# Masked score maxima of a graph attention: three bank-aligned pieces per head in place of four of 800 columns

## The chip, the cores and the metric

The program runs on one core of a Trainium2 chip. The metric is device time in microseconds (us), from the first to the last work of one execution; shown is the median over runs. Within the profile, "span" is the time from the first to the last recorded instruction of one execution.

## The reference

A graph of 3125 nodes with 128 features passes through four layers, each followed by a residual sum and a layer normalisation. The last layer is an attention over the edges. The part that matters here is its softmax maximum, for each destination node and each of 8 heads of 16 features:

```python
q = (feat @ Wq).reshape(N, HEADS, OUT_FEATS)
k = (feat_c @ Wk).reshape(N, HEADS, OUT_FEATS)
e = jnp.einsum('ehd,ehd->eh', k[src], q[dst]) / math.sqrt(OUT_FEATS * HEADS)
m = jax.ops.segment_max(e, dst, num_segments=N)
e_exp = jnp.exp(e - m[dst])
```

The kernel doesn't gather edges. It holds the graph as a dense matrix of edge counts (3200 by 3200, nodes padded to 25 tiles of 128) and computes scores for all pairs of nodes; where there is no edge, a very large number is subtracted before the maximum is taken.

## The kernel before

The program is a chain of stages, each a block of instructions written out by hand for every engine, with semaphores between engines. Nothing plans the order: it is the order in the source. The stages are: sorting and counting the edges, three rounds of aggregation, projection of the heads, `score_maxima` (the stage that is changed), `attend` (exponentials, weights and weighted sums), and the feed-forward part.

In `score_maxima` the outer unit is a tile `i` of 128 destination nodes, 25 in all. For each tile and each of 8 heads, TensorE multiplies the tile's queries (96 rows, 128 nodes) with all 3200 keys, and the result lies in PSUM as 128 partitions by 3200 columns of float32. PSUM has 8 banks of 512 such columns, so the row of one head doesn't fit beside a second one. Before the change the row goes through in `PIECES` = 4 pieces of `W` = 800 columns (`scores`, L729 is the line of the helper `matmul` that issues all of them); each piece is one matmul of 512 columns and one of 288. `buffer(n)` places piece n in one of `BUFFERS` = 3 buffers of two banks each, banks 0 to 5, in turn.

VectorE takes a piece with one fused instruction at L1687: it subtracts the mask `barred` of the same columns from the scores, writes the difference to a scratch (`lowered`, in the room of `mixed`), and takes the maximum along the row, which a second, short instruction of the same line puts into `partial`. After the 32 pieces of a tile a `tensor_reduce` at L1691 joins the four partial maxima of each head.

The mask comes from the edge counts. The counts of a tile are loaded as a column of blocks (SyncE, L1505, two slots), TensorE turns them by multiplying with a unit matrix (`turn`, 7 groups of 4 blocks of 128 columns, the last with one block), and ScalarE turns the counts into 0 or a very large number (L1653, `barred`, two slots). A group lies in one bank; the groups alternate between banks 6 and 7 (`turn_place`). The groups for tile i+1 are issued on TensorE among the scores of tile i, one group after each head's fourth piece, for the first 7 heads.

After each pair of tiles GpSimd splits the maxima into three bfloat16 parts (`put`, L1709 to L1716), TensorE turns them (in bank 7, `put_place`), ScalarE copies them out (L1658), and SyncE stores them and loads them as extra rows of the queries.

The first tile is special: its pieces go in the order of key pieces, all heads of the first 800 keys, then all heads of the next, because the keys still arrive from DRAM (`keys_in`). The semaphore `piece_done` counts VectorE's finished pieces and lets TensorE overwrite a buffer; `scored` counts TensorE's finished pieces. In the steady state a score piece waits for the piece three back, but the first two of a tile for the piece two back, since 32 pieces don't divide by 3 buffers. Both engines run the tiles in hardware loops over pairs of tiles (`Fori`); VectorE's loop body holds two tiles.

Of the kernel before, what the change touches and what calls it, by code (L numbers as in the profile page):

```python
# [16 lines left out]
TP = 128  # L17
# [12 lines left out]
W = 4  # L30
# [697 lines left out]
def matmul(pe, out, lhs_t, rhs, start, stop):  # L728
    return pe.matmul(out, lhs_t, rhs, start=start, stop=stop, skip_group_check=True)  # L729
# [779 lines left out]
def score_maxima(nc, counts_dram, parts_dram, put_dram, parts, queries, keys, maxima, room, eye, column, column_in, kept,  # L1509
                 keys_in, queries_in, put_stored, put_in):  # L1510
    BUFFERS = 3
    W = PIECE
    MASKS = -(-TILES // 4)
    PAIRS = TILES // 2
    ROWS = 2 * HEADS * 3
    with ExitStack() as ctx:
        def sb(name, shape, dt):
# [5 lines left out]
        lowered = room[:, 0:2 * W].rearrange("p (k w) -> p k w", k=2)  # L1523
# [5 lines left out]
        rows = room[0:ROWS, 2 * W:2 * W + PUTS * TP // 2].bitcast(BF16).rearrange("p (t n) -> p t n", n=TP)  # L1529
# [4 lines left out]
        per = HEADS * PIECES  # L1534

        def buffer(n):
            at = n % BUFFERS * 1024
            return psum[0:TP, at:at + W]

        def turn_place(g):  # L1540
            return psum[0:TP, 3072 + (g % 2) * 512:3072 + (g % 2) * 512 + 4 * TP]

        def put_place(tiles):
            return psum[0:tiles * HEADS * 3, 3584:3584 + TP]

        def order(first):

            if first:
                return [(h, c) for c in range(PIECES) for h in range(HEADS)]
            return [(h, c) for h in range(HEADS) for c in range(PIECES)]  # L1550

        block = ctx.enter_context(nc.Block())

# [26 lines left out]
        @block.tensor  # L1580
        def _(pe):
            def turn(i, s, g, first=False):

                if g == 0:
                    pe.wait_ge(column_in[s], (i - s) * 8 + 16)
                if g == 0 and not first:
                    pe.wait_ge(mask_set, i * MASKS)
                if g >= 2:
                    pe.wait_ge(mask_set, i * MASKS + (g - 1))
                for j in range(4 * g, min(4 * g + 4, TILES)):  # L1590
                    ins = matmul(pe, turn_place(g)[:, (j - 4 * g) * TP:(j - 4 * g + 1) * TP],
                                 column[:, s, j, :], eye16[:, :], True, True)
                ins.then_inc(turned, 1)

            def scores(i, next_slot=None, first=False, puts=None):

                for n, (h, c) in enumerate(order(first)):
                    if first and h == 0:
                        pe.wait_ge(keys_in[c], 16 * len(TERMS_K))
                    back = 2 if n < 2 else BUFFERS  # L1600
                    pe.wait_ge(piece_done, i * per + (n + 1 - back + BUFFERS))
                    w = min(W, N - c * W)
                    at = buffer(n)
                    for m in range(0, w, MMW):
                        v = min(MMW, w - m)
                        ins = matmul(pe, at[:, m:m + v], queries[0:KR, h, bass.ds(i * TP, TP)],
                                     keys[0:KR, h, c * W + m:c * W + m + v], True, True)
                    ins.then_inc(scored, 1)
                    g = n // PIECES
                    if next_slot is not None and n % PIECES == PIECES - 1 and g < MASKS:  # L1610
                        if g == 1 and puts is not None:
                            pe.wait_ge(put_copied, puts + 1)
                        turn(i + 1, next_slot, g)

            def put(t, tiles, masks):
                pe.wait_ge(split_set, t + 1)
                pe.wait_ge(mask_set, masks)
                matmul(pe, put_place(tiles), split[:, 0:tiles * HEADS, :].rearrange("p h m -> p (h m)"),
                       eye_bf[:, :], True, True).then_inc(put_turned, 1)

            def of_pair(t):
                scores(t * 2 + 1, 0, puts=t)
                scores(t * 2 + 2, 1)
                put(t, 2, t * 2 * MASKS + (3 * MASKS + 6))
# [12 lines left out]
            scores(TILES - 1)  # L1637
            put(PAIRS - 1, 2, TILES * MASKS)
            pe.wait_ge(put_copied, PAIRS + 1)
            put(PAIRS, 1, TILES * MASKS)  # L1640

        @block.scalar
        def _(act):
            act.sem_inc(put_copied, 1)
            act.wait_ge(big_set, 3)

            def mask(i, s, first=False):
                if not first:
                    act.wait_ge(piece_done, (i - 1) * per + BUFFERS)
                for g in range(MASKS):  # L1650
                    w = (min(4 * g + 4, TILES) - 4 * g) * TP
                    act.wait_ge(turned, i * MASKS + (g + 1))
                    act.activation(barred[:, s, 4 * g * TP:4 * g * TP + w], turn_place(g)[:, 0:w], ACT.Relu,  # L1653
                                   bias=big[:, 0:1], scale=-BIG).then_inc(mask_set, 1)
# [7 lines left out]
            mask(1, 1)  # L1662
            with act.Fori(0, PAIRS - 1) as t:
                mask(t * 2 + 2, 0)
                mask(t * 2 + 3, 1)
                put(t, 2)
            mask(TILES - 1, 0)
            put(PAIRS - 1, 2)
            put(PAIRS, 1)

        @block.vector
        def _(dve):
            dve.tensor_copy(eye16[:, :], eye[:, :]).then_inc(big_set, 1)
            dve.tensor_copy(eye_bf[:, :], eye[:, :]).then_inc(big_set, 1)
# [4 lines left out]
            def largest(i, s, first=False):  # L1679
                dve.wait_ge(reduced, i + 1)  # L1680
                dve.wait_ge(mask_set, (i + 1) * MASKS)
                for n, (h, c) in enumerate(order(first)):
                    w = min(W, N - c * W)
                    dve.wait_ge(piece_done, i * per + (n - 1 + BUFFERS))
                    wait_apart(dve, scored, i * per + (n + 1), passed)
                    at = h * PIECES + c
                    dve.tensor_tensor_reduce(lowered[:, n % 2, 0:w], buffer(n)[:, 0:w], barred[:, s, c * W:c * W + w],  # L1687
                                             1.0, -FMAX, ALU.subtract, ALU.max,
                                             partial[:, s, at:at + 1]).then_inc(piece_done, 1)
                dve.wait_ge(piece_done, i * per + (per + BUFFERS))  # L1690
                dve.tensor_reduce(maxima[:, bass.ds(i, 1), :].rearrange("p o h -> p (o h)"),  # L1691
                                  partial[:, s, :].rearrange("p (h c) -> p h c", c=PIECES), AX_X, ALU.max
                                  ).then_inc(reduced, 1)

            largest(0, 0, first=True)
            with dve.Fori(0, PAIRS) as t:
                largest(t * 2 + 1, 1)
                largest(t * 2 + 2, 0)
# [503 lines left out]
```

## Time and profile before

| | us |
|---|---|
| median of 3 runs | 3186.07 |
| lowest and highest | 3184.98, 3186.54 |
| the profiled execution, own time | 3185.47 |
| its span | 3183.7 |
| `score_maxima`: first L1687 to last L1687 start | 1529.6 to 2287.6 |
| VectorE busy in the span | 2488.7 (78%) |
| TensorE busy in the span | 2497.0 (78%) |
| mean granted TensorE clock | 0.835 of full |

Durations in groups are sums over their instructions; "busy" of a group counts overlapping time once. A TensorE instruction is listed twice: PEld is the load of weights, PE the multiplication, whose end is modelled. The idle time named in a row is that of the engine just before the instruction, with what released it. A "<-" between tile names reads "written from".

### The profile page before, as it was taken

How to read it: one execution, taken by the hardware profiler on the slowest of the kernel's cores; microseconds unless marked ns; L12 is line 12 of the kernel's file. 1: busy time of each engine (PE TensorE's matmuls, PEld its weight loads, DVE VectorE, ACT ScalarE, POOL GpSimd, SP SyncE). 2: the span in 40 equal slices, each digit the busy share in tenths (PEclk: the TensorE clock that was granted, in tenths of full speed). 3: DMA queues.
4: the chain of work that ended last, by engine and by line, in shares of the span. 5: the costliest groups of instructions: out<-in, count | busy, mean ns of one | idle time of the engine just before them, and what ended most of it. 6: DMA issues, size and time to landing. Idle time of an engine off the chain costs nothing. (4 is left out here: it accounts for less than half of the span.)

```text
span 3183.7 us, 47061 instructions
## 1 busy us (share of the span) xinstructions
PE 2497.0 (78%) x16074; PEld 1151.4 (36%) x16074; DVE 2488.7 (78%) x4696; ACT 1132.5 (36%) x1674; POOL 65.5 (2%) x122
## 2 busy tenths in 40 slices
PE   0114777769989799996799999999899899898853
PEld 0112333334434344443222222222244444444552
DVE  8787999973176433325799999999899999999966
ACT  0001555540042100002111111111188888888732
POOL 2000000000000000000200000000000000000000
PEclk9998999999989799997555555555599999999976
DMA  0002000019200100002900000000111111111000
GB/s 21 0 0 82 1 1 1 1 44 217 52 1 1 42 1 1 21 1 55 173 31 32 21 31 32 21 31 21 22 22 33 32 33 29 26 33 32 12 9 21
DMA packets 190763, 98.52 MB, mean 31 GB/s; under 512 B 169033, under 2 KB 184191, under 8 KB 190079
## 3 DMA queue, kind: packets, MB, share of 16 engines
q1 hardware_dynamic: 188911, 90.54, 11.6%
q0 software_dynamic: 1536, 4.92, 1.0%
q8 instruction: 126, 2.06, 0.3%
q10 hardware_dynamic: 144, 0.62, 0.1%
q14 instruction: 46, 0.38, 0.0%
HBM read 60.81 MB, written 28.80 MB: 28 GB/s over the span
## 5 line engine op out<-in xcount | busy, mean ns | idle before, releaser
L1687 DVE CUSTOM_DVE_ANT_0 mixed<-sm_psum,barred 128x800 f32<-128x800 f32 x800 | 731.2, 987 | 25.4 <-PE sm_psum L729 13.7
L729 PE MATMUL sm_psum<-keys,queries 96*128 96x512 bf16 x1600 | 658.3, 530 | 62.9 <-DVE partial L1687 31.0
L1889 DVE SCALAR_TENSOR_TENSOR weights<-weights,at_column 128x2048 f32<-128x2048 f32 (+1 forms) x325 | 692.0, 2204 | 18.6 <-DMA at_column<-edge_counts 12.6
L1872 ACT ACTIVATE weights<-at_psum 128x1024 f32<-128x1024 f32 x625 | 607.1, 1022 | 115.3 <-PE at_psum L729 111.0
L729 PE MATMUL at_psum<-weights,values 128*17 128x256 f32 (+1 forms) x5200 | 337.7, 378 | 44.7 <-DVE weights L1889 43.0
L729 PE MATMUL at_psum<-queries,keys 99*128 (+2 forms) x2600 | 337.4, 273 | 17.1 <-issue 11.9
L729 PE MATMUL aggregated<-dense,p_parts 128*128 128x512 f16 (+1 forms) x1575 | 324.8, 362 | 9.9 <-DVE p_parts L1222 5.2
L1653 ACT ACTIVATE barred<-sm_psum,big 128x512 bf16<-128x512 f32 (+1 forms) x175 | 111.8, 641 | 583.4 <-PE sm_psum L729 583.1
L729 PEld LDWEIGHTS sm_psum<-keys,queries 96*128 (+1 forms) x1600 | 125.0, 117 | 490.2 <-DVE partial L1687 429.1
L729 PEld LDWEIGHTS at_psum<-queries,keys 99*128 99x128 bf16 x2600 | 224.5, 99 | 172.7 <-ACT weights L1872 116.5
L724 ACT ACTIVATE dense<-count_psum 128x512 f32 x358 | 213.8, 597 | 197.3 <-PE count_psum L729 186.0
L729 PE MATMUL aggregated<-dense,l_parts 128*128 128x512 f16 (+1 forms) x1050 | 215.9, 362 | 31.0 <-DVE l_parts L886 29.7
L729 PE MATMUL count_psum<-wide,node 128*128 128x512 f16 x716 | 195.8, 355 | 34.8 <-DVE wide L675 29.0
L675 DVE TENSOR_SCALAR wide<-across,feat 128x512 f16<-128x512 f16 x716 | 188.3, 331 | 34.1 <-PE count_psum L729 34.0
L729 PEld LDWEIGHTS aggregated<-dense,p_parts 128*128 128x128 bf16 x1575 | 149.3, 99 | 169.7 <-issue 8.3
L1211 DVE SCALAR_TENSOR_TENSOR p_full<-b_p,prop_scale,p_rows 128x128 f32<-128x128 f32 x75 | 26.3, 351 | 226.5 <-ACT p_rows L1201 226.5
L358 PE MATMUL sort_psum<-shape_consts,node 128*128 128x128 f32 x112 | 27.5, 427 | 210.9 <-DVE node L278 210.9
L729 PEld LDWEIGHTS at_psum<-weights,values 128*17 128x17 f32 x5200 | 119.7, 97 | 187.3 <-DVE weights L1889 105.8
L1201 ACT ACTIVATE p_rows<-aggregated,prop_scale 128x128 f32<-128x128 f32 x75 | 27.6, 368 | 350.4 <-PE aggregated L729 350.4
L729 PEld LDWEIGHTS aggregated<-dense,l_parts 128*128 128x128 bf16 x1050 | 95.7, 99 | 143.6 <-DVE l_parts L886 29.9
L729 PE MATMUL count_psum<-dense,eye 128*128 x357 | 81.3, 228 | 71.4 <-ACT dense L724 68.3
L729 PE MATMUL count_psum<-late,node 128*128 128x256 f16 x716 | 118.4, 247 | 0.0
(284 smaller groups left out, 2136.7 us busy)
## 6 DMA issues: line engine op xcount, KB each, us to landing
edge_counts<-dense SPq DMA_DIRECT2D x25, 800.0 KB, 9.4
sm_column<-edge_counts SPq DMA_DIRECT2D x25, 800.0 KB, 4.4
at_column<-edge_counts SPq DMA_DIRECT2D x25, 416.0 KB, 5.1
at_column<-edge_counts SPq DMA_DIRECT2D x25, 384.0 KB, 4.8
dense<-dense SPq DMA_DIRECT2D x7, 800.0 KB, 7.0
head_parts<-parts SPq DMA_DIRECT2D x8, 600.0 KB, 21.0
queries<-head_parts POOLq DMA_DIRECT2D x24, 200.0 KB, 15.7
keys<-head_parts SPq DMA_DIRECT2D x24, 200.0 KB, 16.6
```

The costliest lines, as they stand in the source:

```text
L358: ins = pe.transpose(psum[:, first + g, b * 128:(b + 1) * 128], halves[:, now, at:at + 128], eye)
L675: dve.tensor_scalar(wide[w % WIDE][j][:, :], across[:, 0:(W - j) * 128], stream[:, k:k + 1], None, ALU.is_equal).then_inc(wide_set, 1)
L724: act.activation(dense[:, bass.ds(starting[w % AT_ONCE], W * 128)], psum[:, w % BANKS, :], ACT.Copy).then_inc(moved, 1)
L729: return pe.matmul(out, lhs_t, rhs, start=start, stop=stop, skip_group_check=True)
L1201: act.activation(rows[:, t % ROWS, :], projection, ACT.Copy, scale=prop_scale[:, t % TILES:t % TILES + 1]).then_inc(rows_set, 1)
L1211: dve.scalar_tensor_tensor(out=whole, in0=b_p[:, layer, :], scalar=prop_scale[:, j:j + 1], in1=rows[:, t % ROWS, :], op0=ALU.mult, op1=ALU ...
L1653: act.activation(barred[:, s, 4 * g * TP:4 * g * TP + w], turn_place(g)[:, 0:w], ACT.Relu, bias=big[:, 0:1], scale=-BIG).then_inc(mask_set, 1)
L1687: dve.tensor_tensor_reduce(lowered[:, n % 2, 0:w], buffer(n)[:, 0:w], barred[:, s, c * W:c * W + w], 1.0, -FMAX, ALU.subtract, ALU.max, pa ...
L1872: act.activation(to, scores_at(u, units, wide), ACT.Exp, scale=SCORE_SCALE).then_inc(exp_set, 1)
L1889: dve.scalar_tensor_tensor(out=of, in0=of, scalar=FMAX, in1=edges, op0=ALU.min, op1=ALU.mult).then_inc(weighted, 1)
```

## The change

A head's 3200 columns are taken in three pieces, `THIRDS` = 1024, 1024 and 1152 columns, and piece c always lies in the banks that its columns have in a row of PSUM: banks 0 and 1, banks 2 and 3, banks 4, 5 and (its last 128 columns) 6. So a score piece always waits for the piece three back, at a tile's beginning too. The turned counts have one bank, bank 7, which the turned maxima (`put`) use as well: each group waits until ScalarE has taken the group before it, and the first group of a tile (not the second) waits for the copy of the last `put`. The first tile keeps its four pieces of 800 and its order; the second tile waits until all pieces of the first are done, since the buffers lie differently. TensorE's first two pairs of tiles are written out and not in a loop. The scratch `lowered` and the place of `rows` behind it grow with the widest piece.

```diff
+    THIRDS = [(0, 1024), (1024, 1024), (2048, N - 2048)]
+    BROADEST = max(w for _, w in THIRDS)
+    PER_TILE = len(THIRDS) * HEADS
+    FIRST = PIECES * HEADS
+    BASE = BUFFERS + FIRST - PER_TILE
...
-        def turn_place(g):
-            return psum[0:TP, 3072 + (g % 2) * 512:3072 + (g % 2) * 512 + 4 * TP]
+        turn_place = psum[0:TP, 3584:3584 + 4 * TP]
...
-                if g == 0 and not first:
-                    pe.wait_ge(mask_set, i * MASKS)
-                if g >= 2:
-                    pe.wait_ge(mask_set, i * MASKS + (g - 1))
+                if g or not first:
+                    pe.wait_ge(mask_set, i * MASKS + g)
...
+            def scores(i, next_slot=None, puts=None, early=False):
+                if early:
+                    pe.wait_ge(piece_done, BUFFERS + FIRST)
+                for n in range(PER_TILE):
+                    h, c = divmod(n, len(THIRDS))
+                    start, w = THIRDS[c]
+                    pe.wait_ge(piece_done, i * PER_TILE + (BASE + n + 1 - len(THIRDS)))
+                    for m in range(start, start + w, MMW):
+                        v = min(MMW, start + w - m)
+                        ins = matmul(pe, psum[0:TP, m:m + v], queries[0:KR, h, bass.ds(i * TP, TP)],
+                                     keys[0:KR, h, m:m + v], True, True)
+                    ins.then_inc(scored, 1)
+                    if next_slot is not None and c == len(THIRDS) - 1 and h < MASKS:
+                        if h == 0 and puts is not None:
                             pe.wait_ge(put_copied, puts + 1)
-                        turn(i + 1, next_slot, g)
+                        turn(i + 1, next_slot, h)
...
             def put(t, tiles, masks):
                 pe.wait_ge(split_set, t + 1)
+                pe.wait_ge(put_copied, t + 1)
                 pe.wait_ge(mask_set, masks)
...
-            scores(0, 1, first=True)
-            with pe.Fori(0, 2) as t:
-                of_pair(t)
+            first_scores()
+            scores(1, 0, early=True)
+            scores(2, 1)
+            put(0, 2, 4 * MASKS)
+            of_pair(1)
...
+            def largest(i, s):
                 dve.wait_ge(reduced, i + 1)
                 dve.wait_ge(mask_set, (i + 1) * MASKS)
+                for n in range(PER_TILE):
+                    h, c = divmod(n, len(THIRDS))
+                    start, w = THIRDS[c]
+                    dve.wait_ge(piece_done, i * PER_TILE + (BASE + n - 1))
+                    wait_apart(dve, scored, i * PER_TILE + (FIRST - PER_TILE + n + 1), passed)
+                    dve.tensor_tensor_reduce(lowered[:, n % 2, 0:w], psum[0:TP, start:start + w],
+                                             barred[:, s, start:start + w], 1.0, -FMAX, ALU.subtract, ALU.max,
+                                             partial[:, s, n:n + 1]).then_inc(piece_done, 1)
```

## Rows read from the trace of the kernel before

**Rows 1.** Page, costliest groups: busy us, mean ns of one, idle before.
```profile
L1687 DVE CUSTOM_DVE_ANT_0 mixed<-sm_psum,barred 128x800 f32<-128x800 f32 x800 | 731.2, 987 | 25.4 <-PE sm_psum L729 13.7
L729 PE MATMUL sm_psum<-keys,queries 96*128 96x512 bf16 x1600 | 658.3, 530 | 62.9 <-DVE partial L1687 31.0
```

**Rows 2.** Waits, 1600 to 2280 us: total us, times, longest.
```profile
PEld sm_psum L729 <- DVE partial L1687: 392.6, 529, 1.7
...
DVE mixed L1687 <- PE sm_psum L729: 8.1, 11, 0.8
```

**Rows 3.** Timeline of VectorE in steady state: start us, us; eighteen pieces apart.
```profile
1699.10 0.99 DVE L1687 CUSTOM_DVE_ANT_0 mixed<-sm_psum,barred 128x800 f32<-128x800 f32 x1
...
1715.50 0.99 DVE L1687 CUSTOM_DVE_ANT_0 mixed<-sm_psum,barred 128x800 f32<-128x800 f32 x1
```

**Rows 4.** Groups by form, from 2290 us: the same instruction at two widths.
```profile
L1889 DVE SCALAR_TENSOR_TENSOR weights<-weights,at_column 128x2048 f32<-128x2048 f32 x300 | 663.3, 2286 | 18.6 <-DMA at_column<-edge_counts 12.6 <-ACT weights L1872 5.8
L1889 DVE SCALAR_TENSOR_TENSOR weights<-weights,at_column 128x1024 f32<-128x1024 f32 x25 | 28.7, 1219 | 0.0
...
L1894 DVE COPY taken<-at_psum 128x512 f32<-128x512 f32 x12 | 8.2, 687 | 0.0
...
L1894 DVE COPY taken<-at_psum 128x256 f32<-128x256 f32 x1 | 0.4, 425 | 0.8 <-PE at_psum L729 0.8
```

**Rows 5.** Timeline, tile boundary inside VectorE's loop body.
```profile
1716.41 0.09 DVE L1687 DVE_READ_ACCUMULATOR2_ANT partial<- 128x1 f32 x1
...
1716.64 0.19 DVE L1691 TENSOR_REDUCE maxima<-partial 128x32 f32 x1
...
1717.18 0.99 DVE L1687 CUSTOM_DVE_ANT_0 mixed<-sm_psum,barred 128x800 f32<-128x800 f32 x1 [0.36 <-DVE maxima L1691]
```

**Rows 6.** Timeline, tile boundary where VectorE's loop turns.
```profile
1685.16 0.99 DVE L1687 CUSTOM_DVE_ANT_0 mixed<-sm_psum,barred 128x800 f32<-128x800 f32 x1
...
1685.39 2.34 PE L729 MATMUL sm_psum<-keys,queries 96*128 96x512 bf16 x6 [0.83 <-DVE partial L1687]
...
1687.25 0.99 DVE L1687 CUSTOM_DVE_ANT_0 mixed<-sm_psum,barred 128x800 f32<-128x800 f32 x1 [0.76 <-PE sm_psum L729]
```

**Rows 7.** Timeline, first tile, where the second key piece has arrived.
```profile
1540.21 2.93 PE L729 MATMUL sm_psum<-keys,queries 96*128 96x512 bf16 x8 [4.66 <-DMA keys<-head_parts]
1540.62 0.39 PEld L729 LDWEIGHTS sm_psum<-keys,queries 96*128 96x128 bf16 x2 [0.27 <-issue]
1541.24 0.99 DVE L1687 CUSTOM_DVE_ANT_0 mixed<-sm_psum,barred 128x800 f32<-128x800 f32 x1 [4.29 <-issue]
1541.28 0.39 PEld L729 LDWEIGHTS sm_psum<-keys,queries 96*128 96x128 bf16 x2 [0.28 <-issue]
```

**Rows 8.** Timeline, one turned group among the scores.
```profile
1699.64 0.60 PEld L729 LDWEIGHTS sm_psum<-sm_eye,sm_column 128*128 128x128 f16 x4 [0.28 <-issue]
```

**Rows 9.** Busy time by window: PE, PEld, DVE, ACT, POOL, then granted clock.
```profile
1600.00:1800.00 200.00, 185.84 (x601) 54.76 (x599) 195.75 (x433) 31.18 (x50) 4.10 (x18) 0.50 0.08 25
```

**Rows 10.** Groups by form, 1600 to 2280 us: ScalarE's mask.
```profile
L1653 ACT ACTIVATE barred<-sm_psum,big 128x512 bf16<-128x512 f32 x131 | 90.0, 687 | 456.4 <-PE sm_psum L729 456.4
```

**Rows 11.** Timeline, the first masks, first piece, and third key piece.
```profile
1524.05 1.03 PE L729 MATMUL sm_psum<-sm_eye,sm_column 128*128 128x128 f16 x8 [7.38 <-DVE big L1675]
1524.76 4.30 ACT L1653 ACTIVATE barred<-sm_psum,big 128x512 bf16<-128x512 f32 x7 [7.78 <-PE sm_psum L729]
...
1525.50 1.19 PE L729 MATMUL sm_psum<-sm_eye,sm_column 128*128 128x128 f16 x8 [0.42 <-ACT barred L1653]
...
1529.57 0.99 DVE L1687 CUSTOM_DVE_ANT_0 mixed<-sm_psum,barred 128x800 f32<-128x800 f32 x1 [5.59 <-PE sm_psum L729]
...
1550.58 0.99 DVE L1687 CUSTOM_DVE_ANT_0 mixed<-sm_psum,barred 128x800 f32<-128x800 f32 x1 [1.96 <-issue]
```

**Rows 12.** Timeline, from the first tile to the second.
```profile
1564.98 0.99 DVE L1687 CUSTOM_DVE_ANT_0 mixed<-sm_psum,barred 128x800 f32<-128x800 f32 x1
...
1566.65 0.99 DVE L1687 CUSTOM_DVE_ANT_0 mixed<-sm_psum,barred 128x800 f32<-128x800 f32 x1 [0.46 <-DVE maxima L1691]
```

More of the change, by code:

```diff
@@ L1522, in score_maxima @@
         barred = sb("barred", [TP, 2, N], BF16)
-        lowered = room[:, 0:2 * W].rearrange("p (k w) -> p k w", k=2)
+        lowered = room[:, 0:2 * BROADEST].rearrange("p (k w) -> p k w", k=2)
         partial = sb("partial", [TP, 2, HEADS * PIECES], F32)
@@ L1528, in score_maxima @@
         split = sb("put_split", [TP, 2 * HEADS, 3], BF16)
-        rows = room[0:ROWS, 2 * W:2 * W + PUTS * TP // 2].bitcast(BF16).rearrange("p (t n) -> p t n", n=TP)
+        rows = room[0:ROWS, 2 * BROADEST:2 * BROADEST + PUTS * TP // 2].bitcast(BF16).rearrange("p (t n) -> p t n", n=TP)
         psum = ctx.enter_context(nc.psum_tensor("sm_psum", [128, 4096], F32))
@@ L1533, in score_maxima, with first_buffer @@
             "sm_reduced", "sm_passed", "put_step", "put_split_set", "put_turned", "put_copied")
-        per = HEADS * PIECES
-        def buffer(n):
+        turn_place = psum[0:TP, 3584:3584 + 4 * TP]
+        def first_buffer(n):
             at = n % BUFFERS * 1024
             return psum[0:TP, at:at + W]
-        def turn_place(g):
-            return psum[0:TP, 3072 + (g % 2) * 512:3072 + (g % 2) * 512 + 4 * TP]
         def put_place(tiles):
             return psum[0:tiles * HEADS * 3, 3584:3584 + TP]
[L1546 to L1550, printed above, removed]
         block = ctx.enter_context(nc.Block())
@@ L1585, in turn @@
                     pe.wait_ge(column_in[s], (i - s) * 8 + 16)
-                if g == 0 and not first:
-                    pe.wait_ge(mask_set, i * MASKS)
-                if g >= 2:
-                    pe.wait_ge(mask_set, i * MASKS + (g - 1))
+                if g or not first:
+                    pe.wait_ge(mask_set, i * MASKS + g)
                 for j in range(4 * g, min(4 * g + 4, TILES)):
-                    ins = matmul(pe, turn_place(g)[:, (j - 4 * g) * TP:(j - 4 * g + 1) * TP],
+                    ins = matmul(pe, turn_place[:, (j - 4 * g) * TP:(j - 4 * g + 1) * TP],
@@ L1592, in turn, with first_scores @@
                                  column[:, s, j, :], eye16[:, :], True, True)
                 ins.then_inc(turned, 1)
-            def scores(i, next_slot=None, first=False, puts=None):
-                for n, (h, c) in enumerate(order(first)):
-                    if first and h == 0:
+            def first_scores():
+                for n in range(FIRST):
+                    c, h = divmod(n, HEADS)
+                    if h == 0:
                         pe.wait_ge(keys_in[c], 16 * len(TERMS_K))
[L1600 to L1606, printed above, removed]
+                    if n >= BUFFERS:
+                        pe.wait_ge(piece_done, n + 1)
+                    for m in range(0, W, MMW):
+                        v = min(MMW, W - m)
+                        ins = matmul(pe, first_buffer(n)[:, m:m + v], queries[0:KR, h, 0:TP],
@@ L1607, in scores @@
                                      keys[0:KR, h, c * W + m:c * W + m + v], True, True)
                     ins.then_inc(scored, 1)
-                    g = n // PIECES
-                    if next_slot is not None and n % PIECES == PIECES - 1 and g < MASKS:
-                        if g == 1 and puts is not None:
+                    if n % PIECES == PIECES - 1 and n // PIECES < MASKS:
+                        turn(1, 1, n // PIECES)
+            def scores(i, next_slot=None, puts=None, early=False):
[12 more added lines that the diff above has]
+                        if h == 0 and puts is not None:
@@ L1623, in of_pair @@
                 scores(t * 2 + 2, 1)
-                put(t, 2, t * 2 * MASKS + (3 * MASKS + 6))
+                put(t, 2, t * 2 * MASKS + 4 * MASKS)
             pe.wait_ge(big_set, 3)
@@ L1638, in _ @@
             put(PAIRS - 1, 2, TILES * MASKS)
-            pe.wait_ge(put_copied, PAIRS + 1)
             put(PAIRS, 1, TILES * MASKS)
@@ L1648, in mask @@
                 if not first:
-                    act.wait_ge(piece_done, (i - 1) * per + BUFFERS)
+                    act.wait_ge(piece_done, (i - 1) * PER_TILE + BASE)
                 for g in range(MASKS):
@@ L1652, in mask @@
                     act.wait_ge(turned, i * MASKS + (g + 1))
-                    act.activation(barred[:, s, 4 * g * TP:4 * g * TP + w], turn_place(g)[:, 0:w], ACT.Relu,
+                    act.activation(barred[:, s, 4 * g * TP:4 * g * TP + w], turn_place[:, 0:w], ACT.Relu,
                                    bias=big[:, 0:1], scale=-BIG).then_inc(mask_set, 1)
@@ L1661, in _ @@
             mask(0, 0, first=True)
-            mask(1, 1)
+            mask(1, 1, first=True)
             with act.Fori(0, PAIRS - 1) as t:
@@ L1677, in _, with first_largest @@
             dve.sem_inc(reduced, 2)
-            def largest(i, s, first=False):
+            def first_largest():
+                dve.wait_ge(mask_set, MASKS)
+                for n in range(FIRST):
+                    c, h = divmod(n, HEADS)
+                    dve.wait_ge(piece_done, n - 1 + BUFFERS)
+                    wait_apart(dve, scored, n + 1, passed)
+                    at = h * PIECES + c
+                    dve.tensor_tensor_reduce(lowered[:, n % 2, 0:W], first_buffer(n), barred[:, 0, c * W:c * W + W],
+                                             1.0, -FMAX, ALU.subtract, ALU.max,
+                                             partial[:, 0, at:at + 1]).then_inc(piece_done, 1)
+                dve.wait_ge(piece_done, FIRST + BUFFERS)
+                dve.tensor_reduce(maxima[:, 0, :], partial[:, 0, :].rearrange("p (h c) -> p h c", c=PIECES),
+                                  AX_X, ALU.max).then_inc(reduced, 1)
@@ L1680, in largest @@
+            def largest(i, s):
                 dve.wait_ge(reduced, i + 1)
                 dve.wait_ge(mask_set, (i + 1) * MASKS)
[L1682 to L1689, printed above, removed]
@@ L1690, in largest @@
-                dve.wait_ge(piece_done, i * per + (per + BUFFERS))
+                for n in range(PER_TILE):
[6 more added lines that the diff above has]
+                                             partial[:, s, n:n + 1]).then_inc(piece_done, 1)
@@ L1691, in largest @@
+                dve.wait_ge(piece_done, i * PER_TILE + (BASE + PER_TILE))
                 dve.tensor_reduce(maxima[:, bass.ds(i, 1), :].rearrange("p o h -> p (o h)"),
-                                  partial[:, s, :].rearrange("p (h c) -> p h c", c=PIECES), AX_X, ALU.max
+                                  partial[:, s, 0:PER_TILE].rearrange("p (h c) -> p h c", c=len(THIRDS)), AX_X, ALU.max
                                   ).then_inc(reduced, 1)
-            largest(0, 0, first=True)
+            first_largest()
```

## Prediction

> **What bounds the kernel now.** I read the page's costliest groups first, then the waits of the changed stage, then its timeline at four places. The chain of waits is of no use here: it reaches back only through the last normalisation. The costliest group of the whole kernel is VectorE's masked maximum, 800 pieces, 731.2 us busy, with 25.4 us of idle time before them in all [rows 1]. Its first and last start stand in the table above (1529.6 and 2287.6), so over 758 us VectorE is nearly never without it. The waits say the same from the other side: TensorE waits for VectorE 529 times, 392.6 us in all, while VectorE waits for TensorE 11 times, 8.1 us [rows 2]. So VectorE's time per piece sets the stage. A piece doesn't take its 0.99 us duration, since successive ones overlap: from one start to the next it is (1715.50 - 1699.10) / 18 = 0.911 us [rows 3].
>
> **Three pieces for four, in tiles 1 to 24.** I split 0.911 us into a part that goes with columns and one that doesn't. The same instruction at 2048 and 1024 columns takes 2286 and 1219 ns: 1067 / 1024 = 1.042 ns per column. A copy that reads PSUM at 512 and 256 columns gives (687 - 425) / 256 = 1.023 [rows 4]. I take 1.042, as it comes from an instruction with two tensor inputs, like ours. 800 columns are then 0.833 us, and 0.078 us is the fixed part. A head has 3200 columns either way; only the number of fixed parts falls, from four to three. New starts are 0.078 + 1.067 = 1.145 us apart for 1024 columns and 0.078 + 1.200 = 1.278 for 1152. A head: before 4 x 0.911 = 3.645, after 2 x 1.145 + 1.278 = 3.567. Saved: 0.078 x 8 heads x 24 tiles = 0.078 x 192 = **15.0 us**. With 1.023 per column the fixed part would be 0.093 and the saving 17.8. The other ends are nothing, if all of 0.911 goes with columns (1.139 ns each), and 29.5, if the fixed price were duration less columns, 0.987 - 0.833 = 0.154. The instructions at two widths lie by 1.04, so I keep 15.0.
>
> By the Trainium skill (VectorE: DVE Perf Modes, the TRN2 errata) a VectorE instruction has a fixed 58 cycles from SBUF and 120 from PSUM at 0.96 GHz. That would be 60 or 125 ns, and an estimated saving of 11.6 or 24 us; the trace's 0.078 between starts lies near the lower.
>
> Does the wider access cost anything? A piece of 800 crosses one bank border, four per head; 1024, 1024 and 1152 cross one, one and two, four again. I cost it at nothing; no row shows a VectorE read over three banks.
>
> **TensorE must stay ahead.** Its granted clock is 0.50 (1.2 GHz) throughout, and it is busy 185.84 of 200 us [rows 9]. Its own pace: the weight loads at 1540.62 and 1541.28, one piece apart, give 0.66 us per 800 columns, so 2.64 per head, plus 0.60 for a turned group [rows 7, 8]: 3.24, against VectorE's 3.645 before and 3.567 after. One head as a recurrence, with VectorE's last piece of the head before done at 0: TensorE starts the third piece at 0.15 (release to start, 1685.39 less 1685.16 + 0.08, [rows 6]), ends it at 1.10, turns until 1.70, and then computes the next head's first piece until 2.55. That is usable some 0.37 later (1541.24 - 1540.21 - 0.66 [rows 7]), at 2.92; VectorE wants it at 3.567. The second is issued until 3.40 and wanted at 4.71. The thinnest cover is 0.65 us per head, so all of TensorE's wait for buffers stays beside VectorE's work, and costs nothing. Were the cover gone, the head would be TensorE's 3.24 and more (rivals).
>
> **One bank for turned counts.** A group waits for ScalarE to have read the group before. Groups are a head apart (3.57 us), a mask takes 0.69 [rows 10], and so the wait has been met long before. What is queued behind it, the next head's score pieces, isn't delayed. The same holds for `put`: its copy and the last mask of the next tile come several pieces before they are wanted. SyncE's column loads hang on the last turned group of a tile, and it keeps its place within the tile. Cost 0, in 24 tiles.
>
> For the very first tile this isn't so: seven groups follow each other directly. Before, ScalarE does them without a gap in 4.30 us [rows 11]. After, each takes the chain turn to mask start 0.71, mask 0.69, mask end to next turn 0.05 (1525.50 less 1525.45): 1.45 us. The last mask starts at the latest at 1524.76 + 6 x 1.45 = 1533.46 and, being narrow, ends near 1533.8, against 1529.06: **4.8 us later**. VectorE's first piece moves from 1529.57 to 1534.4, and its eight pieces of the first keys end at 1541.7. The second keys release it at 1541.24 today, after 4.29 us of waiting [rows 7], so 0.4 is left over; the next wait for keys has 1.96 [rows 11]. Arrival of the keys hides it all: 0. Without that cover it is 4.8.
>
> **From tile 0 to tile 1.** Now TensorE may start only when VectorE has finished the last piece. Last start to next start is 1566.65 - 1564.98 = 1.67 us [rows 12]. After: 0.99 until done, 0.15 to TensorE, 0.85 for 1024 columns, 0.37 until usable: 2.36. **+0.7 us**, once. Its bounds are 0, if the gap of an ordinary boundary [rows 5] covered all of it, and 1.5, if the 0.77 of that gap came on top.
>
> **Other boundaries.** Within the loop body the gap from reading out to the next piece is 0.77 [rows 5]; where the loop turns it is 0.44 more, and the profile names TensorE [rows 6]. But TensorE started at 1685.39 and its first 800 columns are usable 1.03 later, at 1686.42, well ahead of 1687.25. I read the 0.44 as the turn of VectorE's own loop, which stays. The reduction shrinks by 8 columns: 24 x 0.008 = 0.2 us less. TensorE's written-out pairs cost nothing while it is ahead.
>
> **Sum**, against the profiled execution's own 3185.47 (span 3183.7 and 1.8 around it): 3185.47 - 15.0 - 0.2 + 0.7 = 3171.0. That execution is 0.6 below the median, so I forecast between the two bases: **3171.3 us**.
>
> **Rivals.** (a) The extra 0.44 where the loop turns is TensorE's after all, and the third buffer takes it away: 12 x 0.44 = 5.3 less, 3166.0. For it speaks the releaser that the rows name, against it the times just given. 0.10. (b) The fixed part is the 0.154 of the duration: 3171.3 - 14.5 = 3156.8. The starts 0.911 apart speak against it. 0.03. (c) The change doesn't do what it says: the price goes by columns, or the three-bank piece eats the gain. 3186.07 + 0.7 - 0.2 = 3186.6, no change. The slopes speak against the first; for the second there is no row. 0.07. (d) Slower: at 1.2 GHz TensorE, with 93% of the time taken, no longer gets ahead, and the release of each piece shows: 3.24 + 3 x 0.15 = 3.69 per head, 192 x (3.69 - 3.645) = 8.6 more than before, 3195. It decides from the point at which a TensorE head takes over 3.645; the busy share speaks for it, the 0.65 of cover against it. 0.08. The forecast itself has 0.72.
>
> **How the numbers follow.** A measurement of this kernel tells about 0.2% (6.4 us) from no change. Forecast, (a) and (b) are faster: 0.85; (c) 0.07; (d) 0.08. The range reaches down past (a) to 3165, and up to 3177 for the case that the keys hide nothing (3171.3 + 4.8) and noise of 0.8; (b), (c) and (d), 0.18, stay out.
>
> **What would show it.** In the profile after: pieces of 1024 and 1152 columns that last about 1.22 and 1.35 us and start 1.145 and 1.278 apart; VectorE's idle time before its pieces hardly larger; first piece near 1534, the second keys' piece near 1541.5, the second tile's first one 2.3 to 2.4 after the last start of the first; boundaries of 0.77 and 1.2 us as now; the last piece about 14.5 us earlier, and `attend` as long as it is. I am wrong if starts of 1024 columns are over 1.17 apart, if VectorE waits for TensorE inside heads, or if the 0.44 goes.

## The result

Over eight runs of each, the median went from 3186.64 us (3184.84 to 3189.14) to 3174.90 us (3171.87 to 3182.86), 11.7 us less. The ratio worked out from all runs is 0.9966, with a 95% interval of 0.9955 to 0.9977, so 7 to 14 us faster. The profiled execution took 3173.63 us (span 3171.8) against 3185.47 (span 3183.7) before. The forecast was 3171.3 with a range of 3165 to 3177: the median lies in it, 3.6 us above the forecast.

The costliest groups of the page after (busy us, mean ns, idle before) answer to [rows 1]. The maxima take 29.5 (the first tile, below) and 686.8 us against 731.2, and are no longer the costliest group:

```profile
L1911 DVE SCALAR_TENSOR_TENSOR weights<-weights,at_column 128x2048 f32<-128x2048 f32 (+1 forms) x325 | 692.3, 2199 | 24.7 <-DMA at_column<-edge_counts 12.6
L1709 DVE CUSTOM_DVE_ANT_0 mixed<-sm_psum,barred 128x1024 f32<-128x1024 f32 (+1 forms) x576 | 686.8, 1264 | 14.0 <-DVE maxima L1713 12.9
```

Note the first line as well: it belongs to the stage `attend`, which wasn't changed, and its idle time is 24.7 us, against 18.6 in the page before. That I had not forecast.

The groups by form of 1500 to 2290 us, after, give each width its own row. The durations are those forecast from 0.987 us and 1.042 ns per column (1.22 and 1.35):

```profile
L1709 DVE CUSTOM_DVE_ANT_0 mixed<-sm_psum,barred 128x1024 f32<-128x1024 f32 x384 | 454.1, 1220 | 14.0 <-DVE maxima L1713 12.9 <-PE sm_psum L729 1.1
L1709 DVE CUSTOM_DVE_ANT_0 mixed<-sm_psum,barred 128x1152 f32<-128x1152 f32 x192 | 259.8, 1353 | 0.0
...
L1694 DVE CUSTOM_DVE_ANT_0 mixed<-sm_psum,barred 128x800 f32<-128x800 f32 x32 | 29.5, 987 | 12.8 <-PE sm_psum L729 9.7 <-issue 3.1
```

VectorE's timeline after, in steady state, answers to [rows 3]. The columns are start, duration, instruction. From the first start to the second, 1744.31 - 1743.16 = 1.15; the third piece takes 1746.73 - 1745.45 = 1.28 to the next start; 1.145 and 1.278 were forecast:

```profile
1743.16 1.22 DVE L1709 CUSTOM_DVE_ANT_0 mixed<-sm_psum,barred 128x1024 f32<-128x1024 f32 x1 [0.77 <-DVE maxima L1713]
...
1744.31 1.22 DVE L1709 CUSTOM_DVE_ANT_0 mixed<-sm_psum,barred 128x1024 f32<-128x1024 f32 x1
...
1745.45 1.35 DVE L1709 CUSTOM_DVE_ANT_0 mixed<-sm_psum,barred 128x1152 f32<-128x1152 f32 x1
...
1746.73 1.22 DVE L1709 CUSTOM_DVE_ANT_0 mixed<-sm_psum,barred 128x1024 f32<-128x1024 f32 x1
```

The waits of 1600 to 2270 us after answer to [rows 2]. VectorE no longer waits for TensorE at all in this stretch; what was put down to TensorE 11 times is now VectorE's own reduction, at all 22 boundaries, and the longest is still 0.8:

```profile
PEld sm_psum L729 <- DVE partial L1709: 370.6, 380, 1.4
...
DVE mixed L1709 <- DVE maxima L1713: 12.6, 22, 0.8
```

**Where the 11.85 us between the two spans went.** I cut each trace at four instructions that all kernels here have: the first cast of `score_maxima`, the start of the last maximum, and the first and the last start of the weighting instruction in `attend`. "Link" is from the last maximum to the first weighting, "rest" is all after the last weighting. All are us, of one profiled execution each:

| kernel | ahead | maxima | link | attend | rest | span |
|---|---|---|---|---|---|---|
| before | 1523.6 | 764.0 | 14.0 | 718.8 | 163.3 | 3183.7 |
| after | 1522.0 | 750.0 | 14.3 | 725.3 | 160.2 | 3171.8 |
| pair back in the loop | 1521.3 | 751.6 | 14.2 | 724.9 | 162.3 | 3174.3 |
| attend written out | 1522.6 | 750.6 | 14.3 | 712.6 | 160.8 | 3160.9 |
| third piece split | 1522.5 | 766.4 | 13.1 | 722.7 | 163.1 | 3187.8 |
| before, pairs written out | 1522.6 | 764.8 | 13.7 | 719.5 | 161.9 | 3182.5 |
| before, one bank | 1523.0 | 764.1 | 14.0 | 718.7 | 163.3 | 3183.1 |
| turns doubled | 1521.6 | 750.7 | 14.3 | 719.4 | 162.4 | 3168.4 |
| late join | 1522.1 | 729.9 | 14.3 | 724.4 | 160.0 | 3150.6 |
| 64 waits more | 1524.1 | 749.3 | 14.4 | 719.6 | 160.2 | 3167.6 |
| 128 waits more | 1524.9 | 750.6 | 14.2 | 719.3 | 162.5 | 3171.5 |
| late join, attend written out | 1524.3 | 730.9 | 14.3 | 713.0 | 160.4 | 3142.9 |

The changed stage became 14.1 us shorter up to the start of its last piece (13.7 up to that piece's end, since it is wider now); 14.5 was forecast. `attend` became 6.5 us longer. The stage ahead and the rest scatter by some 3 us between executions of any kernel here (1521.3 to 1524.9, 160.0 to 163.3) and gave 1.6 and 3.1. What remained to be found out: is the saving really the fixed part of an instruction, do the bank and the third buffer cost or give nothing, and why does `attend` change.

### The profile page after: what moved, and what is told of

It reads as the page before. It is cut to its first block and busy times, and to the rows that moved or that the text cites. A ratio compares the mean times of both kernels' runs of the same rounds, so it can differ in the third digit from the quotient of the medians.

```text
span 3171.8 us, 45625 instructions
## 1 busy us (share of the span) xinstructions
PE 2469.6 (78%) x15882; PEld 1142.9 (36%) x15882; DVE 2472.8 (78%) x4312; ACT 1132.7 (36%) x1674; POOL 65.6 (2%) x122
## 3 DMA queue, kind: packets, MB, share of 16 engines
q1 hardware_dynamic: 188911, 90.54, 11.7%
## 5 line engine op out<-in xcount | busy, mean ns | idle before, releaser
L1911 DVE SCALAR_TENSOR_TENSOR weights<-weights,at_column 128x2048 f32<-128x2048 f32 (+1 forms) x325 | 692.3, 2199 | 24.7 <-DMA at_column<-edge_counts 12.6
L1709 DVE CUSTOM_DVE_ANT_0 mixed<-sm_psum,barred 128x1024 f32<-128x1024 f32 (+1 forms) x576 | 686.8, 1264 | 14.0 <-DVE maxima L1713 12.9
L729 PE MATMUL sm_psum<-keys,queries 96*128 96x512 bf16 (+2 forms) x1408 | 625.3, 574 | 74.4 <-DVE partial L1709 63.5
```

The costliest lines, as they stand in the source:

```text
L1709: dve.tensor_tensor_reduce(lowered[:, n % 2, 0:w], psum[0:TP, start:start + w], barred[:, s, start:start + w], 1.0, -FMAX, ALU.subtract, A ...
L1911: dve.scalar_tensor_tensor(out=of, in0=of, scalar=FMAX, in1=edges, op0=ALU.min, op1=ALU.mult).then_inc(weighted, 1)
```

## The experiments

**One instruction more, all else equal.** VectorE takes the third piece in two instructions; TensorE, banks and waits are those of the changed kernel.

```diff
+                    if c == 2:
+                        dve.tensor_tensor_reduce(lowered[:, n % 2, 0:1024], psum[0:TP, start:start + 1024],
+                                                 barred[:, s, start:start + 1024], 1.0, -FMAX, ALU.subtract, ALU.max,
+                                                 partial[:, s, at:at + 1])
+                        start, w, at = start + 1024, w - 1024, at + 1
...
```

> The changed kernel with VectorE taking the third piece of a head in two instructions, 1024 and 128 columns, in tiles 1 to 24; TensorE and the banks as changed. VectorE again has four instructions per head, over the same 3200 columns. Theory F (a fixed 0.078 us per instruction is all that the change gains): 192 x 0.078 = 15.0 us come back, with 0.2 for the wider reduction: 15.2 us over the changed kernel, near 3190 us. Rival P (the gain is from the buffers, TensorE further ahead and no piece two back at a tile's start): under 3 us come back. Rival D (the fixed part is the 0.154 us by which the duration exceeds the columns): 29.5 us come back.

Measured: 3189.47 us (11 runs, 3185.82 to 3195.66), 14.6 over the changed kernel's median. In the table the stage is 766.4 against 750.0, but its last maximum is now the instruction of 128 columns, which starts 1.145 us behind the start of the third piece; up to the same point the stage is 765.2, which is 15.3 longer. Theory F gave 15.2; P (under 3) and D (29.5) fall. The saving is the number of instructions, at about 0.078 us each, and not the buffers; `attend` stays long (722.7) with four instructions per head too, so its length doesn't come from VectorE's pieces.

**The bank alone.** The kernel before, with the turned counts and turned maxima in one bank.

```diff
-            return psum[0:TP, 3072 + (g % 2) * 512:3072 + (g % 2) * 512 + 4 * TP]
+            return psum[0:TP, 3584:3584 + 4 * TP]
...
-                if g == 0 and not first:
-                    pe.wait_ge(mask_set, i * MASKS)
-                if g >= 2:
-                    pe.wait_ge(mask_set, i * MASKS + (g - 1))
+                if g or not first:
+                    pe.wait_ge(mask_set, i * MASKS + g)
...
```

> The kernel before with only the turned counts and the turned maxima in one bank, as the change has it; pieces of 800 columns in three buffers stay. Forecast theory: the first masks end 4.4 to 4.8 us later and the first piece starts that much later, the arrival of the keys hides it, and in the other tiles the group before has long been read: no change, within 0.5 us of the kernel before. Rival: each group's wait holds back the score pieces behind it by 0.1 us or more, 168 groups, 17 us slower.

Measured: 3187.64 us against 3187.65 of the kernel before beside it, ratio 1.0001 (0.9992 to 1.0010). The stage took 764.1 against 764.0. The first piece did start 10.1 us after the first cast, not 6.0 (by the pieces' starts, 1533.12 - 1523.00 and 1529.57 - 1523.60), and the keys' arrival covered these 4.1 us. The rival falls.

**TensorE given more to do.** Each group of counts is turned twice.

```diff
-                for j in range(4 * g, min(4 * g + 4, TILES)):
-                    ins = matmul(pe, turn_place[:, (j - 4 * g) * TP:(j - 4 * g + 1) * TP],
+                for again in range(1 if first else 2):
+                    for j in range(4 * g, min(4 * g + 4, TILES)):
+                        ins = matmul(pe, turn_place[:, (j - 4 * g) * TP:(j - 4 * g + 1) * TP],
...
```

> The changed kernel with each group of counts turned twice on TensorE (the same result), 0.60 us more per head for seven of eight heads, except for the first tile's masks. Forecast theory with the recurrence: TensorE's head becomes 2.64 + 1.20 = 3.84 us and exceeds VectorE's 3.567, so TensorE becomes the bound: 24 tiles of 7 such heads (23 of them turn counts; the last turns none), 161 x (3.84 - 3.57) = 43 us slower, less the slack of one head per tile without a group, 23 x 0.9 = 21: between 22 and 43 us slower, and VectorE's waits for TensorE appear inside heads. Rival (TensorE has far more room than the clock of 0.50 says): no change. Rival (TensorE was on the edge already): more than 60 us slower.

Measured: 3170.75 us (4 runs, 3168.33 to 3171.68). The theory was wrong: neither its 22 to 43 us nor VectorE's waits for TensorE came. Its first rival had it right that nothing would be lost, as TensorE had more room than the clock of 0.50 says; what neither had is that the room would come from the clock, which moved. The windows show it (busy us and count of TensorE, its weight loads, VectorE, ScalarE, GpSimd, then the granted clock, DMA share and GB/s); the changed kernel's comes first:

```profile
1600.00:1800.00 200.00, 182.01 (x558) 53.25 (x556) 195.62 (x335) 31.84 (x52) 4.12 (x18) 0.50 0.09 29
```

and that of the kernel with doubled turns:

```profile
1600.00:1800.00 200.00, 156.10 (x728) 57.31 (x726) 195.62 (x333) 31.84 (x52) 4.09 (x18) 0.76 0.09 29
```

There are 728 matmuls in place of 558, yet TensorE is busy for less time, since the granted clock is 0.76 in the mean, between its levels of 1.2 and 2.4 GHz, and no longer 0.50. VectorE's 195.62 us are the same to the last digit and the stage is 750.7 us long. So VectorE bounds the stage, but the point at which TensorE would take over could not be measured this way; it stays open. The median is 4 us below that of the changed kernel, and `attend` is 5.9 us shorter (719.4); the doubled turns have moved the code of `attend` too (next experiments).

**TensorE's code.** The changed kernel's `attend` shows where its time goes. Here is TensorE's timeline around one turn of its loop in `attend`, after, with the idle time in brackets (the last matmul before it started at 2624.34 and ended 1.06 later), and then VectorE's:

```profile
2629.24 0.98 PE L729 MATMUL at_psum<-queries,keys 99*128 x6 [3.84 <-issue]
...
2632.01 2.29 DVE L1911 SCALAR_TENSOR_TENSOR weights<-weights,at_column 128x2048 f32<-128x2048 f32 x1 [1.12 <-ACT weights L1894]
```

TensorE does nothing for 3.84 us and waits for nobody ("issue"); exponentials run dry, and VectorE, the stage's bound, stands still. The loop's own line names the instruction. The rows of `pe.Fori` in `attend` (PEldq is TensorE's sequencer) give its branches (nanoseconds, min/median/max; the fifth, of 76, leaves the loop), before:

```profile
L1851 PEldq COMPARE_BRANCH  x5: 76/3347/3867, 2521.8 to 2984.9; - x5
```

after:

```profile
L1873 PEldq COMPARE_BRANCH  x5: 76/4441/4744, 2506.6 to 2976.1; - x5
```

and, for comparison, the loop of `score_maxima` in the kernel before:

```profile
L1634 PEldq COMPARE_BRANCH  x9: 76/208/208, 1744.0 to 2225.9; - x9
```

One turn of `attend` holds some 1250 matmuls and as many weight loads (the page counts 5200 and 2600 in 12.5 pairs of tiles; a turn is two pairs), and jumping back over them costs 3.3 to 4.7 us; in `score_maxima`, with 179 matmuls a turn (two tiles of 64 score and 25 turning matmuls, and one of `put`), 0.21. The Trainium skill (Runtime: NRT & Kernel Launch, Instruction fetch mechanics) says that a taken branch to a target outside the window of pages held makes the engine fetch that page before it can go on. These rows agree. But `attend`'s loop is the same in both kernels. Why would it cost more after? First, a pair of tiles was put back into TensorE's loop in `score_maxima`:

```diff
-            of_pair(1)
             pe.wait_ge(queries_in[1], 16 * len(TERMS_Q) * (PIECES - 1))
-            with pe.Fori(2, PAIRS - 1) as t:
+            with pe.Fori(1, PAIRS - 1) as t:
```

> The changed kernel with TensorE's second pair of tiles (tiles 3 and 4) back inside its loop, so that some 500 TensorE instructions less stand ahead of the attend stage; everything else as changed. Theory C (code position): what attend lost after the change (its VectorE work took 718.8 us before and 725.3 after, TensorE's loop branch in it 3.3 to 3.9 us before and 4.4 to 4.7 after) hangs on how much TensorE code stands ahead of attend's loop. Then the branch times move away from 4.4 to 4.7 and attend's length moves with them by some us. Rival R (chance of the single execution): branch times scatter from run to run whatever the code; this kernel shows anything from 3.3 to 4.7 and its median is that of the changed kernel, within 1.5 us. For score_maxima both theories expect no change: VectorE's pieces 1.145 and 1.278 apart.

Measured: 3176.58 us (6 runs, 3171.89 to 3179.78). The branches did leave 4.4 to 4.7:

```profile
L1872 PEldq COMPARE_BRANCH  x5: 76/3475/3525, 2507.2 to 2976.5; - x5
```

but `attend` did not follow them (724.9). TensorE's timeline of this kernel shows a part of the reason: the branch's own stop ends at 2628.09, after 2.88 us, and then there is a second one, up to 2630.98, that the changed kernel doesn't have.

```profile
2630.98 1.89 PE L729 MATMUL at_psum<-weights,values 128*17 128x256 f32 x11 [0.69 <-issue]
```

So the experiment was half a hit: the branch depends on the code ahead, but it isn't the whole stall, and my forecast that the length moves with it was wrong. Next comes the kernel before, with only its two pairs written out:

```diff
-            with pe.Fori(0, 2) as t:
+            for t in range(2):
                 of_pair(t)
```

> The kernel before with only one edit: TensorE's first two pairs of tiles written out in place of a loop of two turns. Theory C: score_maxima stays as it is (first to last piece 758.1 us), the branches in attend go from 3.3 to 3.9 us to another value, and attend's 718.8 us moves by some us, up to the +6.5 of the changed kernel. Rival R: no difference, 3185 to 3189 us, branches anywhere.

Measured: 3186.23 us, ratio to the kernel before 0.9997 (0.9988 to 1.0006), branches 76/3682/3907, `attend` 719.5. Its stage stayed, as both theories said, and `attend` moved by 0.7 only. Writing out the pairs is thus not by itself what costs 6 us; what would be left of theory C is that the exact place counts. That can be tested alone: waits that are already met change nothing but the place of what follows.

```diff
                     if h == 0:
+                        for _ in range(64 if 1 <= c <= 1 else 0):
+                            pe.wait_ge(big_set, 3)
                         pe.wait_ge(keys_in[c], 16 * len(TERMS_K))
```

With 128 waits, the second 64 stand at the wait for the third key piece.

> The changed kernel with 64 waits that are already met on TensorE, put where it waits for the second key piece, so that nothing but the place of all later TensorE code moves by 64 instructions. Theory C (place of the code): the four branches in attend leave the 4.2 to 4.8 us that the three kernels with the changed kernel's TensorE code showed, and attend leaves 722.7 to 725.3 us, by 1 us or more; score_maxima stays at 750 us from its first cast to the last piece. Rival S (the amount of code per page or the stage's own work, not its place): 4.2 to 4.8 and 722.7 to 725.3 again.

> As the kernel with 64 waits, with 64 more at the wait for the third key piece: 128 instructions of shift. Theory C: branches and attend at a third level, or one already seen at another place (718.7 to 719.5 us); rival S: as the changed kernel, 722.7 to 725.3.

Measured: with 64 waits 3170.27 us (5 runs, 3169.38 to 3180.62) and `attend` 719.6; with 128 it was 3173.28 (5 runs, 3171.03 to 3178.49) and 719.3. The branches with 64:

```profile
L1875 PEldq COMPARE_BRANCH  x5: 76/3682/3853, 2507.6 to 2971.8; - x5
```

In the profiled executions 64 idle instructions give back 5.8 of the 6.5 us that `attend` had lost. The medians alone would not show it: they are 4.6 and 1.6 us below the changed kernel's, and the ranges overlap. Rival S falls: the work is the same, only the place of the code differs. Rival R (chance) falls as well: the three kernels with the changed kernel's TensorE code (changed, third piece split, late join) show medians of 4264 to 4524 ns and `attend` 722.7 to 725.3, and the six with other places and one stop show 3347 to 3707 ns (the kernel before, its two variants, doubled turns, both paddings) and `attend` 718.7 to 719.6.

What the place changes can be read from the DMA queue that the page lists as "instruction" (q8: packets, MB, share of the 16 engines). During one branch of the changed kernel, 2624.50 to 2628.94, it has two packets of 16 KB:

```profile
q8 instruction: 2, 0.03, 4.5%
```

and during one of the kernel before, 2637.70 to 2641.01, one:

```profile
q8 instruction: 1, 0.02, 1.8%
```

That holds for all 40 branches of the ten kernels that keep the loop: two packets in the 12 of the three kernels with the changed kernel's TensorE code, one in the 28 others. In each the last packet starts 0.9 to 1.6 us after the branch and the branch ends 1.3 to 1.6 us after that packet. The packet itself takes 0.9 to 1.4 us where it is the only one. In the 12, an earlier packet begins 0.2 to 0.7 us after the branch; in eleven of them it is still under way when the last one starts, and the last packet takes 1.8 to 2.3 us (1.3 in the twelfth). I read it so: the place decides whether another block of code is being fetched when the branch wants its own. Where the borders of the blocks lie isn't shown.

The branches alone don't make up the 6.5 us: the four took 14.4 us before and 18.2 after, 3.9 more. The rest goes with TensorE's clock behind them. These are the ten microseconds behind the changed kernel's first branch and behind its second, with the granted clock as the third number from the end:

```profile
2510.50:2520.50 10.00, 9.14 (x77) 4.53 (x78) 7.10 (x4) 5.60 (x6) 0.00 (x0) 0.66 0.41 80
2628.50:2638.50 10.00, 9.26 (x89) 4.67 (x93) 7.65 (x5) 6.78 (x8) 0.00 (x0) 0.83 0.40 80
```

The two branches are equally long (4.43 and 4.44 us), but from each to the next it is 117.9 and 116.7 us. The fourth is like the first (0.66), the third like the second, and in the kernel before and in both with idle instructions it is 0.83 behind every branch. So two turns of four lose some 1.2 us more, and 3.9 + 2.4 = 6.3 is nearly all of the 6.5. Why the clock stays low for longer behind some of the stops isn't shown. The kernel with the pair back in the loop has 0.66 behind three of its four short branches, beside its second stops: these two go with its `attend` of 724.9, and no run parts them.

The last check takes the branches away:

```diff
-            with pe.Fori(1, WHOLE // 2) as t:
+            for t in range(1, WHOLE // 2):
                 of_pair(t * 2, 0, UNITS)
```

> The changed kernel with TensorE's loop in attend written out (four turns of four tiles each), so that none of the branches of 4.4 to 4.7 us is left. Theory C: these branches stand on the path, since exponentials and weights run dry behind them; VectorE's starts in attend show gaps of 3.4 to 4.1 us in place of 2.2 at them, together some 4 x 2 to 4 x 3 us, so attend becomes 8 to 12 us shorter and the kernel reaches about 3164 us, with less scatter between runs than the changed kernel's 3171.9 to 3182.9. Rival: straight code has to be fetched all the same, and the wait is spread over the stage; no change, 3172 to 3178.

Measured: 3163.17 us (5 runs, 3160.37 to 3165.42), 11.7 below the changed kernel; `attend` 712.6, which is 12.7 shorter, and its five runs lie within 5 us, where the changed kernel's eight lay within 11. TensorE's idle time of its own making ("issue") is cut in half. From the waits of `attend` (total us, times, longest) after the change:

```profile
PEld at_psum L729 <- issue: 56.2, 154, 4.6
```

and with the loop written out:

```profile
PEld at_psum L729 <- issue: 26.7, 109, 0.4
```

where the longest single one is 0.4 us. Straight code shows no such stop, so the rival falls. (The smaller spread isn't shown to come from it: the kernel with the late join keeps the loop, and its four runs lie within 4.2 us.)

**The boundary between tiles.** The forecast had left 0.77 and 1.2 us per boundary as they were. Here the reduction waits behind the third piece of the next tile:

```diff
+                    if n == JOIN and join:
+                        joined(i - 1, 1 - s)
...
-            with dve.Fori(0, PAIRS) as t:
+            largest(1, 1, join=False)
+            largest(2, 0)
+            with dve.Fori(1, PAIRS) as t:
...
```

> The changed kernel with the reduction that joins a tile's partial maxima moved behind the third piece of the next tile, and tiles 1 and 2 outside VectorE's loop. Theory: of the 0.77 us between reading out and the next piece, the chain last piece to reduction to next piece is the cause, and apart from it only the reduction's own 0.1 to 0.2 us is left; where the loop turns its 0.4 may show in part. 23 x 0.5 = 11 us less, near 3163 us, if attend stays as it is. Rival: the 0.77 is the sequencer's register work at a tile's start, which stays; 0 to 3 us less.

Measured: 3153.58 us (4 runs, 3152.36 to 3156.56), 21.3 below the changed kernel, and the stage 20.1 shorter: nearly twice what I expected. VectorE's timeline shows the reduction between two pieces, with no idle time:

```profile
1625.90 1.35 DVE L1710 CUSTOM_DVE_ANT_0 mixed<-sm_psum,barred 128x1152 f32<-128x1152 f32 x1
...
1627.17 0.17 DVE L1718 TENSOR_REDUCE maxima<-partial 128x24 f32 x1
1627.26 1.22 DVE L1710 CUSTOM_DVE_ANT_0 mixed<-sm_psum,barred 128x1024 f32<-128x1024 f32 x1
```

It costs 1627.26 - 1625.90 - 1.278 = 0.08 us now. Of the gap, then, nearly all went when the reduction no longer stood between a piece that it waits for and one that waits for it. The 0.4 where the loop turns went too, though the loop still turns ten times: 12 x 0.77 + 11 x 1.17 = 22.1 before, 23 x 0.09 = 2.1 after, 20.0 less.

**Both together**, the fastest version here:

> Both of the edits that gained, together: the reduction behind the next tile's third piece (alone 3153.6 us, attend 724.4 us in its profile) and TensorE's attend loop written out (alone attend 712.6 us). If they are independent: 3153.6 - (724.4 - 712.6) = 3141.8 us. If the written-out code costs something of its own elsewhere: above 3145.

Measured: 3144.32 us (4 runs, 3142.82 to 3144.74), ratio to the kernel before 0.9860 (0.9844 to 0.9877). The expected 3141.8 was 2.5 low; the table has the stage at 730.9 and `attend` at 713.0, each where it was alone, and 2.2 us more in the part ahead, within that part's scatter.

## Why the prediction came out as it did

- **Three pieces for four, 15.0 us.** Held: starts 1.145 and 1.278 apart, and 14.6 us in the medians (15.3 in the stage) came back when only the number of instructions was restored. The split of 0.911 us into columns and a fixed 0.078 from [rows 3, 4] was the right reading; duration less columns (0.154) would have been twice too much. The third bank cost nothing.
- **One bank, keys hide the first masks.** Held, by the experiment: 0.0. The delay of the first piece was 4.1 us and not 4.8 (I had taken an upper bound).
- **Tile 0 to tile 1, +0.7.** 2.28 us from start to start (1565.98 - 1563.70) against 1.67: +0.6.
- **TensorE stays ahead.** Held in the changed kernel: no wait for it in steady state. That the recurrence may be used to find where this ends did not hold, since it takes the clock as given at 1.2 GHz.
- **The 0.44 where the loop turns is VectorE's own.** Held; rival (a) falls. It stood there after the change (0.77 idle behind the reduction, against 0.36 in the loop's body, and the profile names the reduction and not TensorE), and it went when the reduction was moved.
- **"attend as long as it is".** This failed. The line that TensorE's written-out pairs cost nothing while it is ahead looked at one stage only; which of the edits to TensorE's code moved the loop to its dear place, no run parts (written out in the kernel before, the pairs changed `attend` by 0.7). I had asked what TensorE's new code does to the stage in which it stands, not what it does to the place of the code behind it. It is the term that was missing from the sum: +6.5 in the profiled executions, of which the four longer branches are 3.9 and the longer stretches at the low clock behind two of them some 2.4; 64 idle instructions gave 5.8 of it back. 3186.64 - 14.1 + 6.5 = 3179.0 would be the median if nothing else moved; the measured 3174.9 is lower by about the scatter of the stages around it (1.6 and 3.1 in these two executions). That the forecast of 3171.3 missed by 3.6 only is thus partly luck.

## What to carry to other kernels

Price an instruction by the distance between starts, split by two widths; on VectorE the piece that is left after the columns is what merging saves, 0.078 us here and not the 0.154 that the duration suggests. A short instruction that waits for the long one before it and holds up the next costs a gap (0.77 to 1.17 us here); place it behind an instruction or two of the next unit of work. A hardware loop whose body is thousands of TensorE instructions is a cost to look for in its branch's row, and any edit ahead of it may move that cost: compare stages one by one before an edit is praised or blamed for a few us.

## What had not been expected of the hardware

- TensorE's branch back over some 2500 instructions took 3.3 to 4.8 us, four times in `attend`, and 64 instructions more ahead of it changed it from a median of 4.44 to 3.68 us and the stage by 5.8. In the slower case two packets of the instruction queue overlap during the branch, and the one that it waits for takes 1.8 to 2.3 us in place of 0.9 to 1.4.
- Two equal stops of TensorE can cost differently: behind two branches of 4.4 us the granted clock was 0.66 and 0.83 over ten microseconds, and the first turn was 1.2 us longer.
- More work for TensorE can cost no time at all: 170 matmuls more in 200 us, and the granted clock went from 0.50 to 0.76, the busy time from 182 to 156 us.
